# Another order of stages in the first layer, and half of a table copy moved into the count

## The diff under test

On ScalarE, normalisation moves from second place in a step to the seventh, the second copy of turned nodes gets one more step of lag and stands near the start, the first copy stands last. On TensorE, the three products of the edge chain move ahead of the turns of nodes. Of the 49 pieces of `x`, 24 are copied during the count, and the other 25 in the sort, one in every second step.

```diff
+        COPIED_EARLY = NG // 2
+
+        def copy_rows_of_x(sp, g, copied):
+            n = NODES // NG
+            sp.dma_start(x_table[bass.ds(g * n, n), 0:D], ins["x"][bass.ds(g * n, n), :]).then_inc(copied, 16)
...
         def count_destinations():
...
+                    @block.sync
+                    def _(sp):
+                        def copy_x(g, k, s, first):
+                            copy_rows_of_x(sp, g, copied)
+                        ring_loop(sp, COPIED_EARLY, 2, [(0, copy_x)])
+                        sp.wait_ge(copied, 16 * COPIED_EARLY)
...
         def sort_edges():
...
                         def copy_x(g, k, s, first):
-                            n = NODES // NG
-                            sp.dma_start(x_table[bass.ds(g * n, n), 0:D], ins["x"][bass.ds(g * n, n), :]
-                                         ).then_inc(copied, 16)
+                            if s == 0:
+                                copy_rows_of_x(sp, k + COPIED_EARLY, copied)
                         ring_loop(sp, NG, 2, [(0, load_keys), (1, load_edges), (0, copy_x)])
-                        sp.wait_ge(copied, 16 * NG)
+                        sp.wait_ge(copied, 16 * (NG - COPIED_EARLY))
...
         def first_layer():
...
-                        ring_loop(act, NG, 4, [(2, copy_attr), (8, normalise), (3, silu_hidden), (8, copy_nodes(0)),
-                                               (4, edge_weight), (6, silu_nodes), (8, copy_nodes(1)), (7, root),
-                                               (1, index)])
+                        ring_loop(act, NG, 4, [(1, index), (9, copy_nodes(1)), (3, silu_hidden), (2, copy_attr),
+                                               (4, edge_weight), (6, silu_nodes), (8, normalise), (7, root),
+                                               (8, copy_nodes(0))])
...
                         ring_loop(pe, NG, 4, [(9, multiply_nodes(0)), (4, turn), (2, hidden), (9, multiply_nodes(1)),
-                                              (8, turn_nodes(0)), (1, turn_attr), (8, turn_nodes(1)), (3, edge_weight),
-                                              (6, multiply), (5, hidden_nodes)])
+                                              (6, multiply), (3, edge_weight), (5, hidden_nodes), (8, turn_nodes(0)),
+                                              (1, turn_attr), (8, turn_nodes(1))])
```

More of the change, by code:

```diff
@@ L364, in count_destinations @@
             taken = sem("count_taken")
+            copied = sem("count_copied")
             with ExitStack() as phase:
```

## The program it belongs to

```python
h = jnp.maximum(_layernorm(x, axis=-1), 0.0)
x = x + _L1_gnn_ref(h, edge_index, edge_attr_50, ...)
...
# inside _L1_gnn_ref(x, edge_index, edge_features, ...)
edge_weights = jax.nn.silu(edge_features @ We1 + be1) @ We2 + be2
messages = x[src] * edge_weights
agg = jax.ops.segment_sum(messages, dst, num_segments=x.shape[0])
out = jax.nn.silu(agg @ Wn1 + bn1) @ Wn2 + bn2
return x + out
...
# the network after it, for a node without edges
node_input = jnp.concatenate([x, aggregated, u_expanded], axis=1)
return jax.nn.relu(node_input @ W2.T + b2)
```

## Where the time went without the edit

| | before |
|---|---|
| median time | 3923.27 us (3922.13 to 3923.67) |
| the profiled execution | 3926.37 us, its span 3924.7 us |
| PE, DVE, ACT, POOL busy | 68%, 71%, 47%, 64% of the span |
| windows 1800 to 1900 us (first layer): PE, DVE, ACT, POOL busy | 73.93, 72.00, 66.98, 66.38 us |
| windows 300 to 350 us (sort): PE, DVE, ACT, POOL busy | 31.40, 36.65, 23.34, 26.87 us |
| DMA in the same two windows | share 0.67 at 227 GB/s; share 0.79 at 210 GB/s |
| DMA in the count, 50 to 75 us | share 0.00, DVE busy 25.00 of 25.00 us |

### Profiler output for the unedited kernel

How to read it: one execution, slowest core, us unless ns; L and a number is a source line. 1 busy time by engine, 2 the same in 40 slices (tenths; PEclk the granted TensorE clock), 3 DMA queues, 4 the chain that set the end, 5 groups by cost and what they waited for, 6 DMA issues and landing times. The chain is left out here.

```text
span 3924.7 us, 62015 instructions
## 1 busy us (share of the span) xinstructions
PE 2674.8 (68%) x13260; PEld 2045.0 (52%) x13260; DVE 2789.1 (71%) x6864; ACT 1842.6 (47%) x4372; POOL 2523.8 (64%) x2374
## 2 busy tenths in 40 slices
PE   4666406777767777677777765888886989980564
PEld 1333206666767767455555554666663555550443
DVE  7877507777779999576776785888885677656554
ACT  0444306677646566466666662444443555550000
POOL 0455417777578888566666664777775777760777
PEclk9888758999978888788888887889897999995555
DMA  0787996777679999666666665778774555542654
GB/s 18 197 213 211 169 41 207 221 226 225 205 267 345 342 347 344 217 215 227 228 218 229 223 225 171 263 260 268 256 269 144 166 160 161 160 143 36 169 165 125
DMA packets 719686, 811.83 MB, mean 207 GB/s; under 512 B 239080, under 2 KB 434078, under 8 KB 719596
## 3 DMA queue, kind: packets, MB, share of 16 engines
q1 hardware_dynamic: 625292, 660.32, 56.0%
q0 software_dynamic: 69056, 150.30, 12.3%
q10 hardware_dynamic: 25248, 0.20, 0.7%
HBM read 440.93 MB, written 395.29 MB: 213 GB/s over the span
## 5 line engine op out<-in xcount | busy, mean ns | idle before, releaser
L236 POOL DMA_INDIRECT l_hs<-h_table,l_idx x392 | 392.3, 1001 | 339.3 <-ACT l_idx L1557 166.5
L2564 POOL DMA_INDIRECT out<-l_o,l_row x196 | 215.9, 1101 | 163.2 <-DVE l_o L2607 106.1
L584 POOL DMA_INDIRECT sorted_edges<-sort_edge_in,sort_place_u x196 | 193.6, 988 | 179.1 <-DMA sort_edge_in<-edge_rows 109.7
L236 POOL DMA_INDIRECT c_xs<-x_table,c_idx_a x196 | 185.1, 945 | 156.2 <-ACT c_idx_b L958 96.8
L1862 POOL DMA_INDIRECT out<-l_ot,l_out_idx x196 | 221.0, 1128 | 67.6 <-issue 57.6
L236 POOL DMA_INDIRECT c_ys<-y_table,c_idx x196 | 202.2, 1032 | 81.8 <-issue 46.5
L236 POOL DMA_INDIRECT sc_xs<-x_table,sc_idx x196 | 202.9, 1035 | 73.9 <-issue 56.3
L2164 POOL DMA_INDIRECT by_source<-sc_line,sc_place_u x196 | 203.8, 1040 | 66.0 <-issue 63.6
L1311 PE MATMUL bank<-w_L_gnn_W2l,c_sums 128*128 128x128 f32 x392 | 134.5, 441 | 132.6 <-DVE c_sums L1188 132.6
L236 POOL DMA_INDIRECT c_xd<-x_table,c_idx_b x196 | 185.9, 949 | 59.8 <-issue 58.8
L446 DVE CUSTOM_DVE_ANT_0 sc_picked<-bank,sc_onehot_lo 128x392 f32<-128x392 f32 x196 | 109.6, 566 | 135.3 <-PE bank L474 130.3
(11 more groups left out here) (346 smaller groups left out, 9432.5 us busy)
## 6 DMA issues: line engine op xcount, KB each, us to landing
c_xn<-x SPq DMA_DIRECT2D x196, 256.0 KB, 5.7
x_table<-l_x SPq DMA_DIRECT2D x147, 256.0 KB, 2.0
x_table<-x SPq DMA_DIRECT2D x49, 512.0 KB
y_table<-c_yn SPq DMA_DIRECT2D x98, 256.0 KB
c_yn<-y_table SPq DMA_DIRECT2D x98, 256.0 KB
h_table<-c_hn SPq DMA_DIRECT2D x98, 256.0 KB
x_bare<-c_xhn SPq DMA_DIRECT2D x98, 256.0 KB
l_xn<-x_bare SPq DMA_DIRECT2D x98, 256.0 KB, 2.8
```

The costliest lines, as they stand in the source:

```text
L236: pool.indirect_dma_start(into[:, s, j, :], None, table_ap, bass.IndirectOffsetOnAxis(ap=idx[:, s, j:j + 1], axis=0)).then_inc(done, 16)
L584: pool.indirect_dma_start(sorted_edges, bass.IndirectOffsetOnAxis(ap=place_u[:, s, a:a + 1], axis=0), edge_in[:, s, a, :], None).then_inc( ...
L2564: pool.indirect_dma_start(out, bass.IndirectOffsetOnAxis(ap=row[:, s, j:j + 1], axis=0), o[:, s % 2, j, :], None).then_inc(written[s % 2], 16)
```

## Forecast, written ahead of the run

The prediction took the mutual waits of ScalarE and TensorE to set the first layer's step, with no engine full. Savings of 96 us there and 27 us in the sort gave 3923 - 123 = 3800 us, between 3745 and 3870.

## On the chip

Run time went down by 2.8%.

The changed kernel takes 3813.43 us (median of four runs, 3809.5 to 3828.63) against 3922.84 us for the kernel before on the same chip: 109.4 us less, a ratio of 0.9724 with a 95% interval of 0.9707 to 0.9741.

The account below looks back on a forecast made before the run.

Parts of the forecast that it names:

- TensorE and ScalarE wait for each other, and a late normalisation closes that: First layer: ScalarE waits 4.7 us a step for TensorE, TensorE 3.7 us; normalising late cuts ScalarE's to about 2.7 us.
- The step falls to 12.2 us: First layer: the new order brings the step to 12.2 us, saving 2.0 us in each of 49 steps, 96 us.
- GpSimd's own 11.3 us bound the step: First layer: GpSimd's own 11.3 us a step limits the gain to about 140 us.
- The sort gives 27 us: Sort: with half of the copy gone, VectorE's wait for keys gives back 0.55 us a step, 27 us.
- The count hides the 24 copies: Count: about 75 us of VectorE work with idle DMA should hide the 24 copies.
- The way to the slower side, TensorE's longer serial run at the lower clock: First layer: TensorE's longer run at lower clock makes the step 15.0 us, sort gives nothing: 3965 us; slower 0.05.

## Review

### Why the prediction held in its sum and missed in its parts

The prediction was 3800 us, from 96 us in the first layer and 27 us in the sort. Measured were 3813.43 us, from 68 and 39. That the sum came so near is in part luck: the layer gave 28 us less than forecast and the sort 12 us more. The main cause of the gain is ScalarE's order: normalisation, 3.2 us a step, moved behind the short stages whose results TensorE waits for. With the new orders alone the kernel took 71 us less than before on the same chip, 1.8% of the 2.8% of the whole change. With TensorE's order put back, and on ScalarE only normalisation and the first copy of turned (transposed) nodes behind it moved late, the ratio to the kernel before was 0.958 and the step 11.31 us. TensorE's new order, the other half of the reordering, cost time.

- *TensorE and ScalarE wait for each other, and a late normalisation closes that.* Right in kind. ScalarE's wait for the turned nodes fell from 4.7 to 3.5 us a step, where 2.7 was forecast. TensorE's wait of 3.7 us for the SiLU behind normalisation gave way to one of 1.7 us for the attributes' copy. With TensorE's old order put back, ScalarE's wait was 0.8 us.
- *The step falls to 12.2 us.* This term was mis-sized: 12.74 us, 68 us instead of 96. Two things that the estimate left out meet here. First, it counted nothing for VectorE. In the new timing more of VectorE's instructions meet GpSimd's additions: a scan of 1.28 us took up to 4.81 us, and VectorE went from 9.8 to 12.3 us a step. With those additions cut to 8 columns VectorE needed 8.4 us and the step was 11.35 us. Second, the estimate took TensorE's new order as a gain. With TensorE's old order put back the step was 11.28 us, so the new one cost 1.46 us a step, 70 us. It puts three products of the edge chain between the node product, which waits for VectorE, and the turn that ScalarE waits for. Removing either one takes back the whole 1.4 us; the loss needs both. What is not settled is how much of it is the lower clock. The same node product took 2.05 us shortly after TensorE's wait for the attributes and 1.06 us later in the step; the granted clock was 0.50 from 1904.2 to 1906.2 us and 1.00 from 1912.3 to 1913.4 us, its two levels of 1.2 and 2.4 GHz. From 1750 to 2150 us it was 0.77 after the change, 0.93 with TensorE's old order and 0.86 with the additions cut. No run changed the clock alone.
- *GpSimd's own 11.3 us bound the step.* As a bound it stood: no run with its additions whole went below 11.28 us. In the run that came to it, with TensorE's old order, GpSimd was busy or issuing for all but about 1 us of 400, so the trace points to it as the limit there; no run took work from it under that order. The run with the additions cut reached 11.35 us with GpSimd busy for 179.53 of 400 us; there TensorE and ScalarE still waited for each other, 1.8 and 2.3 us a step.
- *The sort gives 27 us.* Mis-sized on the low side: 39 us. The prediction gave back half of the wait for keys in proportion to the bytes that left. The wait for keys fell from 45.9 to 4.0 us instead. Every second step now has no copy at all in the queue; that this is why was not tested. With no copies in the sort its step fell only another 0.16 us, with VectorE busy 0.88 of it, which points to VectorE as the next bound.
- *The count hides the 24 copies.* Right: it ended at the same 96 us, and the DMA engines fell idle about 10 us earlier. With all 49 copies in it, the sort began 57 us later.
- *The way to the slower side, TensorE's longer serial run at the lower clock.* The lower clock came, 0.84 to 0.77, but beside the gain and not above it.

The section "Who interferes with whom" of the Trainium skill's page "SBUF — State Buffer" says that a VectorE instruction with two inputs in SBUF contends with a GpSimd instruction that reads SBUF, and that the one that comes second is blocked, not slowed. The traces agree: in the kernel after, between 1750 and 2150 us, every scan (two SBUF inputs) that began while one of GpSimd's additions ran took 1.80 to 4.81 us instead of 1.28, 22 of 29, and each of them ended 1.1 us after the end of an addition. The addition of a constant to a PSUM bank, with one SBUF input, kept 661 to 693 ns in the same window.

### What to carry to other kernels

When two in-order engines hand work back and forth, put the long stage that nobody waits for behind the short ones that somebody waits for, and then stop: reordering the other engine as well can put new work between a wait and the hand-over that follows it. Here reordering TensorE as well cost 1.46 us a step. Before a step is priced at the busy times of the old trace, look which VectorE instructions will now run beside GpSimd's elementwise work. Moving half of a transfer out of a loop can return nearly all of its wait, when the loop's next bound is close: here the wait for keys fell from 45.9 to 4.0 us.

### What the runs showed of the hardware that was not expected

VectorE's busy time in a profile holds time in which it is blocked: 12.3 us a step in the kernel after, 8.4 us with GpSimd's additions cut to 8 columns, for the same VectorE instructions. How long one is blocked varies. Of the 22 stretched scans from 1750 to 2150 us, 20 waited for the end of one addition, and GpSimd's next addition then took longer, as here (start us, us, engine, line):

```profile
1896.76 1.27 POOL L1495 TENSOR_TENSOR l_on<-l_x,b_L_gnn_bout 128x512 f32<-128x512 f32 x1 [0.83 <-DVE l_x L1560]
1897.31 1.81 DVE L1513 TENSOR_TENSOR_SCAN l_sums<-l_mask,l_sums,l_msg_t 128x512 f32<-128x512 bf16 x1 [0.22 <-DVE l_msg_t L1506]
1897.99 2.19 POOL L1481 TENSOR_TENSOR l_xh<-l_xh,b_L_gnn_bn 128x512 f32<-128x512 f32 x1
```

The other two waited for three additions in a row, among them the scan of 4.41 us. What decides between the two cases is not shown. With TensorE's old order all five additions of a step ran as one block of 6.2 us. One VectorE instruction with two SBUF inputs was held in it and took 3.75 us instead of 0.70, the scan kept 1.28 us, and VectorE needed 10.9 us a step. That suggests that one long block met by a single such instruction costs less than the same additions in pieces; no run changed that alone.
